# Image loads ahead of the weight loads, and a linear attention whose turns are written out for each engine

## The chip, the cores and the metric

The kernel runs on the 8 cores of one Trainium2 chip, each with 16 of the 128 images. The time is device microseconds of the slowest core, as the median of several executions. The engines are named as in the profile: PE (TensorE matmul), PEld (its weight loads), DVE (VectorE), ACT (ScalarE), POOL (GpSimd), SP (SyncE, which issues all DMAs).

## What is computed

The reference has three stages. The first makes tokens of each 64x64 image: 4x4 patches are averaged, the average is the query of an attention over the 16 pixels of its patch, and the result is projected and added.

```python
q = _ln(reduce_feats, ln_q_w, ln_q_b) @ Wq.T
kv = _ln(unf, ln_kv_w, ln_kv_b) @ Wkv.T
attn = softmax(einsum('bhpd,bhpnd->bhpn', q * scale, k))
h = reduce_feats + aggre @ proj_w.T + proj_b
```

The second adds a linear attention over the tokens (squares of centred queries and keys, normalised, `kv = k2^T v`, `v + q2 kv`, output projection). The third adds a causal attention with rotary positions and a mixture of eight experts, top 2 of each token.

## The kernel before

Each core works on 8 pairs of images (`PAIRS`), with the 2x64 channels on 128 partitions. Four stages are generator functions for each engine, and `yield` ends a turn. `take_turns` builds each engine's instruction stream by calling the generators in the order of a string: `a` is the tokenizer (`tokenize_phase`), `b` the linear attention (`linear_attention_phase`), `c` the causal attention, `d` the experts. Within an engine the instructions run in that order; between engines only semaphores order them.

**Tokenizer.** SP loads the tokenizer's weights `wsb` and constants `csb` (L215, L216), then the weights of the linear attention (L787, L788, through `load_next`), then image pair 0 in four quarters of 512 KB (L226), pair 1 (L222), the spreading constants (L228) and the later pairs. A step `t` has 8 turns `p`, one for each chunk of 512 pixels: PE makes keys of pair t (and values of an earlier pair, six turns behind) in `keys_values`, DVE multiplies them with the queries (`products`, L678). Beside it run the pixel statistics of pair t+1 (`patch_means`, L545: `mean_statistics`, `square_statistics`) and the query chain of pair t+1: `q_mean` on PE (L517), `q_centre` on DVE (L670), `q_squares` on ACT (L366), `q_var` on PE, `q_log` and `q_rsd` on ACT, `q_norm` on POOL (L279), `q_affine` on ACT (L401), `q_project` on PE, `q_copy` on ACT (L407). `logits` (L572) ends a pair's keys. The patch sums that feed `q_mean` are made by DVE for pairs 0 and 1 (`first_sums`, L722) and by POOL for the others (`rows_in_pairs` to `columns_in_fours`).

Ahead of turn 0 stands a prologue: the folding of the tokenizer's weights, the chain and both statistics of pair 0, `first_sums` of pair 1, and in pieces (`next(prepare)`) the folding of the linear attention's weights (`linear_attention_weights`, L800 to L830). In turn 0 the query chain of pair 1 begins with `q_mean(1)` at p = 1 and ends with `q_project(1)` ahead of the keys at p = 7.

**Linear attention.** Four groups of two pairs. A group goes through `transpose_in` (PE, L1057), `transposed` (ACT), `statistics` (DVE), `root_scale`'s square root (ACT), `inverse_roots`, `project` (PE, L1071), scaling of the halves by DVE (`scale_projections`, L1194) and ACT (`scale_second`), `add_bias` and `add_tokens` (POOL), `squares`, `square_sums`, `scale` (POOL), `fourths`, `products` (PE, L1080 to L1092), `products_out`, `key_norms`, `query_norms`, `fold_output`, `fold_norms`, `outputs` (PE, L1107), `finish` and `add_values` (POOL), which gives `h2`. Its turns come from one `step(t, u)` of three or four turns on each engine.

**The barrier.** The first part of the program has `a` and the first nine turns of `b` on every engine (`first_schedule`):

```python
parts = ["a"] * (1 + CHUNKS * PAIRS + 3) + list("b ab aab aab ab ab aaaaa b aa bb")
```

Then all engines meet in a barrier, the first semaphores are cleared, and the second part goes on with `b`, `c` and `d` (`FIRST_TURNS`). In the causal attention the first group goes through `statistics`, `variances`, `roots` and `rms_factor` (DVE, L1816), `use_ut`, `copy_urt` (DVE, L1887), `first_queries`, `first_keys`, `first_key_sines` (PE, L1679) and `rotate_key` to `scores` (PE, L1593).

## Time and profile before

| | us |
|---|---|
| runs, median (lowest to highest) | 540.03 (539.4 to 541.7) |
| the profiled execution's own time | 540.27 |
| its span on the slowest core | 538.2 |
| spans of the eight cores | 536.6 to 538.2 |
| PE busy, of the span | 465.9 |
| DVE, ACT, POOL busy | 369.8, 298.9, 285.9 |
| first token product (L678) starts | 28.80 |
| last sum of the tokenizer (L273) starts | 204.13 |
| first instruction of PE behind the barrier | 211.45 |
| first scores of the causal attention (L1593) | 254.86 |

All rows are of core 7, the slowest, and times in them count from the start of its span. A line gives the start, the duration, the engine, the line and the operation; `xN` is the number of records that were merged (an f32 matmul leaves two). Bracketed is how long the engine was idle before it, and what ended that.

### The profile page before, as it was taken

What the parts mean: (1) busy time and instruction counts of PE and PEld (TensorE: products, weight loads), DVE (VectorE), ACT (ScalarE), POOL (GpSimd) and SP (SyncE); (2) the same over time, 40 slices, a digit from 0 to 9 for tenths busy, and PEclk for the clock granted to TensorE, in tenths of its full rate; (3) what the DMA queues carried; (4) which work ended last, traced back from release to release, by engine and by line L of the source; (5) the groups of instructions that cost most, each with busy time, mean ns of one, the idle gap of its engine ahead of it and who ended that gap; (6) DMA issues with size and microseconds to landing.
All of it is one profiled execution on the core that took longest, in us unless ns stands there. A gap on an engine that the chain in (4) does not pass through costs nothing. (4 is left out here: it accounts for less than half of the span.)

```text
span 538.2 us, 11564 instructions; the slowest of 8 cores (536.6 to 538.2 us)
## 1 busy us (share of the span) xinstructions
PE 465.9 (87%) x4204; PEld 285.6 (53%) x4204; DVE 369.8 (69%) x712; ACT 298.9 (56%) x706; POOL 285.9 (53%) x264
## 2 busy tenths in 40 slices
PE   1699999999997976777998999998778799999997
PEld 1354554555553434656877878787633244434443
DVE  2545789888989894948696785976565664444453
ACT  3466677766834644554766485686552443444442
POOL 0058797797622332754545373756482654466550
PEclk9999999999999997757998999999788999999999
DMA  8990051340000002901040021149002336667500
GB/s 217 347 306 7 2 156 39 122 160 1 2 2 2 1 1 47 271 5 40 1 121 2 2 53 28 41 90 210 8 0 55 76 94 135 136 130 148 130 19 21
DMA packets 18951, 43.41 MB, mean 81 GB/s; under 512 B 6992, under 2 KB 7248, under 8 KB 17872
## 3 DMA queue, kind: packets, MB, share of 16 engines
q1 hardware_dynamic: 18896, 42.68, 30.6%
q8 instruction: 34, 0.56, 0.4%
q14 instruction: 21, 0.17, 0.1%
HBM read 37.30 MB, written 1.18 MB: 72 GB/s over the span
## 5 line engine op out<-in xcount | busy, mean ns | idle before, releaser
L2235 PE MATMUL bank<-h,d_wsb 64*128 64x512 f32 x176 | 88.6, 629 | 10.1 <-DVE d_hidden L2293 7.3
L2190 ACT ACTIVATE d_silu<-bank 128x512 f32<-128x512 f32 x88 | 52.4, 597 | 76.8 <-PE bank L2236 72.3
L1373 POOL TENSOR_TENSOR c_pr<-c_pr,c_rsum 128x512 f32<-128x512 f32 x48 | 50.3, 1049 | 56.7 <-DVE c_rsum L1831 56.4
L1486 ACT ACTIVATE c_pr<-bank,c_mx 128x128 f32<-128x128 f32 (+1 forms) x128 | 52.5, 427 | 35.5 <-DVE c_mx L1824 35.4
L2236 PE MATMUL bank<-d_gate_slots,d_wsb 64*128 64x512 f32 x128 | 65.4, 629 | 0.0
L2293 DVE TENSOR_TENSOR d_more_hidden<-d_silu,bank 128x512 f32<-128x512 f32 x56 | 38.4, 686 | 35.3 <-ACT d_silu L2190 35.1
L678 DVE TENSOR_TENSOR a_prod<-bank,a_q 128x512 f32<-128x512 f32 x64 | 43.9, 686 | 24.6 <-PE bank L589 23.9
L2235 PEld LDWEIGHTS bank<-h,d_wsb 64*128 64x128 f32 x176 | 29.9, 190 | 45.3 <-issue 17.9
L437 ACT ACTIVATE a_wbc<-bank 128x512 f32<-128x512 f32 x64 | 34.6, 593 | 33.8 <-PE bank L611 33.7
L2168 POOL TENSOR_TENSOR d_gate_slots<-h,d_gate_slots 128x512 f32<-128x512 f32 x32 | 41.3, 1300 | 11.4 <-DMA d_gate_slots<-gate_lines 11.4
L1824 DVE TENSOR_REDUCE c_mx<-bank 128x2 f32<-128x512 f32 (+1 forms) x48 | 32.6, 682 | 18.4 <-PE bank L1600 13.9
L686 DVE TENSOR_TENSOR a_vw<-bank,a_wbc 128x512 f32<-128x512 f32 x64 | 43.3, 677 | 1.9 <-issue 0.5
L2159 POOL TENSOR_TENSOR d_more_hidden<-d_more_hidden,d_gate_slots 128x512 f32<-128x512 f32 x18 | 22.7, 1272 | 40.8 <-DVE d_more_hidden L2293 40.7
L694 DVE TENSOR_REDUCE a_ag<-a_vw 128x32 f32<-128x512 f32 x64 | 43.2, 676 | 0.0
L2293 DVE TENSOR_TENSOR d_hidden<-d_silu,bank 128x512 f32<-128x512 f32 x32 | 21.9, 686 | 29.3 <-ACT d_silu L2190 29.3
L611 PE MATMUL bank<-a_wt,a_csb 64*64 64x512 f32 x256 | 40.6, 598 | 0.0
L1614 PE MATMUL bank<-c_csb,c_pr 128*128 128x128 f32 x192 | 30.8, 284 | 10.2 <-POOL c_pr L1373 4.5
L1600 PEld LDWEIGHTS bank<-c_kr,c_qh 128*128 128x128 f32 x256 | 32.0, 196 | 6.1 <-issue 6.0
L1600 PE MATMUL bank<-c_kr,c_qh 128*128 128x128 f32 x256 | 34.7, 279 | 0.0
L589 PE MATMUL bank<-a_x,a_w_key 64*64 64x256 f32 x256 | 32.1, 379 | 2.4 <-DVE a_vw L686 2.3
L593 PE MATMUL bank<-a_x,a_w_value 64*64 64x256 f32 x256 | 32.4, 382 | 1.9 <-DVE a_vw L686 1.9
L593 PE MATMUL bank<-a_early,a_w_value 64*64 64x256 f32 x256 | 32.6, 382 | 0.0
(241 smaller groups left out, 1145.3 us busy)
## 6 DMA issues: line engine op xcount, KB each, us to landing
a_x<-in_x SPq DMA_DIRECT2D x4, 2048.0 KB, 13.7
d_gate_slots<-gate_lines SPq DMA_DIRECT2D x16, 512.0 KB, 9.1
a_early<-in_x SPq DMA_DIRECT2D x3, 2048.0 KB, 28.3
d_gate_slots<-gate_lines SPq DMA_DIRECT2D x16, 252.0 KB
a_early<-in_x SPq DMA_DIRECT2D x4, 512.0 KB, 10.5
c_qh<-in_cc SPq DMA_DIRECT2D x4, 512.0 KB, 10.6
c_qh<-c_qc SPq DMA_DIRECT2D x16, 128.0 KB, 2.3
h<-c_ft SPq DMA_DIRECT2D x16, 128.0 KB, 2.4
```

The costliest lines, as they stand in the source:

```text
L593: last_v = nc.tensor.matmul(pV[j % 2][out_rows, o], w_value[rows, out_rows], patch_row(X[tv % BUFFERS][rows], 2 * g + r), start=True, stop ...
L678: nc.vector.tensor_tensor(by_patch(products_of(CHUNKS * t + p)), by_patch(pK[p % 2][:]), over_pixels(Q[t % 2][:, 32 * p:32 * p + 32]), ALU ...
L686: nc.vector.tensor_tensor(VW[j % 2][:], pV[j % 2][:], WBC[j % 4][:], ALU.mult).then_inc(S["vw_ready"], 1)
L694: nc.vector.tensor_reduce(AG[t % 2][:, 32 * g:32 * g + 32], by_patch(VW[j % 2][:]), AX.X, ALU.add).then_inc(S["ag_ready"], 1)
L1373: nc.gpsimd.tensor_tensor(p, p, each(RSUM[n % 4][:, 0:segments], 512 // segments), ALU.mult).then_inc(S["probs_ready"], 1)
L1486: last = nc.scalar.activation(PR[n % 4][:, o], pS[n % 3][:, o], ACT.Exp, bias=MX[n % 3][:, b:b + 1], accum_out=SUM[n % 4][:, b:b + 1])
L1600: last = nc.tensor.matmul(pS[n % 3][:, m:m + 128], q[:, i, o + 128:o + 256], k[i][:, o + 128 * kb:o + 128 * kb + 128], start=False, stop=( ...
L2168: nc.gpsimd.tensor_tensor(gates, F2[u][:], gates, ALU.mult).then_inc(S["xg_ready"], 1)
L2190: nc.scalar.activation(SG[k][:], pH1[own(t, n)][:], ACT.Silu).then_inc(S["silu_ready"], 1)
L2235: nc.tensor.matmul(pH1[own(t, n)][:], wsb[gate_rows, cols], F2[u][gate_rows, :], start=True, stop=True)
L2236: last = nc.tensor.matmul(third(t, n)[:], wsb[up_rows, cols], gated[up_rows, :], start=True, stop=True)
L2293: nc.vector.tensor_tensor(HG[(UNITS * t + n) % RING][:], SG[g % 2][:], third(t, n)[:], ALU.mult).then_inc(S["hh_ready"], 1)
```

## The change

SP issues the four quarters of pair 0 first, then the tokenizer's weights, then pair 1, and the linear attention's weights behind it. The prologue loses `square_statistics(0)`, `first_sums(1, ..)` and the pieces of `prepare`, which go into turn 0. There `q_mean(1)` moves to p = 6, `q_centre(1)` and `q_var(1)` to p = 7, and `q_norm(1)`, `q_affine(1)` and `q_project(1)` to the first turn of step 1. In the linear attention the common `step` is replaced by a list of turns for each engine. What stands ahead of the barrier differs by engine (`LAST_CHUNKS`): `project(1, 1)` and `project(2, 0)` and the scalings and bias additions that belong to them now stand behind it, `transpose_in(2)` stays ahead of it. `FIRST_TURNS` is new for all four engines. In a shortened diff:

```diff
     def sync(sp, load_next):
-        sp.dma_start(wsb[:], wpack).then_inc(S["consts_loaded"], 16)
-        sp.dma_start(csb[:, 0:A_C["spread"]], cpack[:, 0:A_C["spread"]]).then_inc(S["consts_loaded"], 16)
-        load_next(sp)
-
         def load(t):
 
             wait(sp, "v_ready", CHUNKS * (t - BUFFERS + 1))
@@ -224,7 +220,10 @@
         for k in range(4):
             rows = slice(k * PIX // 4, (k + 1) * PIX // 4)
             sp.dma_start(X[0][:, rows], x_view[0][:, rows]).then_inc(first_rows_loaded[k], 16)
+        sp.dma_start(wsb[:], wpack).then_inc(S["consts_loaded"], 16)
+        sp.dma_start(csb[:, 0:A_C["spread"]], cpack[:, 0:A_C["spread"]]).then_inc(S["consts_loaded"], 16)
         load(1)
+        load_next(sp)
...
         def step(t):
             for p in range(CHUNKS):
+                if t == 1 and p == 0:
+                    q_norm(1)
...
                 if p == 5:
-                    if has(t + 1):
+                    if has(t + 1) and t > 0:
                         q_norm(t + 1)
...
     def scalar(act, prepare_next):
         functions.load(Functions.LOGARITHM_EXPONENTIAL)
+        def fold_weights():
+            act.wait_ge(S["consts_loaded"], 32)
...
+        def fold_bias():
+            act.wait_ge(S["prep_pe"], 3)
+            act.wait_ge(S["prep_dve"], 4)
+            nc.scalar.activation(proj_bias16[:], pB0[:, 2:3], ACT.Identity, bias=proj_b16[:]).then_inc(S["prep_act"], 1)
+            act.wait_ge(S["prep_act"], 6)
+
         prepare = prepare_next(act)
...
         for h in range(4):
             squares(0, h)
         q_squares(0)
-        next(prepare)
+        fold_weights()
         q_log(0)
         q_rsd(0)
-        next(prepare, None)
         q_affine(0)
+        fold_bias()
         mean_squares(0)
         q_copy(0)
-        copy_squares(0)
 
         def step(t):
             for p in range(CHUNKS):
                     squares(t + 1, 0)
+                if t == 0 and p == 1:
+                    copy_squares(0)
                 if p == 1 and has(t + 1):
                     squares(t + 1, 1)
                     squares(t + 1, 2)
-                if p == 2 and has(t + 1):
+                if t == 0 and p in (4, 6):
+                    next(prepare, None)
+                if p == 2 and has(t + 1) and t > 0:
                     q_squares(t + 1)
                 if p == 2 and has(t - 1):
                     exponent(t - 1)
                 if p == 2 and has(t):
                     variance_guard(t)
                 if p == 3:
-                    if has(t + 1):
+                    if has(t + 1) and t > 0:
                         q_log(t + 1)
                     if has(t):
                         pixel_log(t)
                 if p == 4:
-                    if has(t + 1):
+                    if has(t + 1) and t > 0:
                         q_rsd(t + 1)
                     if has(t):
                         pixel_rstd(t)
                 if p == 5 and has(t + 1):
                     squares(t + 1, 3)
                     mean_squares(t + 1)
-                if p == 6 and has(t + 1):
+                if p == 6 and has(t + 1) and t > 0:
                     q_affine(t + 1)
                 if p == 7 and has(t + 1):
                     copy_squares(t + 1)
-                    q_copy(t + 1)
+                    if t > 0:
+                        q_copy(t + 1)
+                if t == 0 and p == 7:
+                    q_squares(1)
+                    q_log(1)
+                    q_rsd(1)
+                if t == 1 and p == 0:
+                    q_affine(1)
+                    q_copy(1)
                 yield
 
         yield
...
-        pe.wait_ge(S["prep_act"], 6)
+
+        def fold_weights():
+            pe.wait_ge(S["prep_dve"], 1)
+            nc.tensor.matmul(pV[0][:, 0:128], c("centre", 128), kv_fold[:], start=True, stop=True).then_inc(S["prep_pe"], 1)
+            nc.tensor.matmul(pB0[:, 0:1], w("wv_swapped", 128), w("lnkv_b", 1), start=True, stop=True).then_inc(S["prep_pe"], 1)
+
+        def fold_bias():
+            pe.wait_ge(S["prep_act"], 5)
+            pe.wait_ge(S["prep_dve"], 4)
+            nc.tensor.matmul(pB0[:, 2:3], proj16[:], v_bias[:], start=True, stop=True).then_inc(S["prep_pe"], 1)
+            pe.wait_ge(S["prep_act"], 6)
+
         prepare = prepare_next(pe)
...
 
         q_mean(0)
-        next(prepare)
+        fold_weights()
         q_var(0)
-        next(prepare)
         mean_statistics(0)
-        square_statistics(0)
+        fold_bias()
         q_project(0)
-        next(prepare, None)
 
         def step(t):
             for p in range(CHUNKS):
                 tv, j = value_turn(t, p)
                 if p % 2 == 0 and has(tv):
                     spread_weights(tv, j // 2)
-                if p == 7 and has(t + 1):
+                if p == 7 and has(t + 1) and t > 0:
                     q_project(t + 1)
                 if p == 0 and has(t - 3):
                     project(t - 3)
                 if has(t) or has(tv):
                     keys_values(t, p)
+                if t == 0 and p == 1:
+                    square_statistics(0)
+                if t == 0 and p in (3, 5, 7):
+                    next(prepare, None)
+                if t == 1 and p == 0:
+                    q_project(1)
                 if p == 1 and has(t - 1):
                     logits(t - 1)
-                if p == 1 and has(t + 1):
+                if p == (6 if t == 0 else 1) and has(t + 1):
                     q_mean(t + 1)
-                if p == 3 and has(t + 1):
+                if p == (7 if t == 0 else 3) and has(t + 1):
                     q_var(t + 1)
                 if p == 4 and has(t + 1):
                     mean_statistics(t + 1)
...
+        def fold_weights():
+            dve.wait_ge(S["consts_loaded"], 32)
+            nc.vector.tensor_scalar(kv_fold[:], w("wkv", 128), w("lnkv_w", 1), None, ALU.mult).then_inc(S["prep_dve"], 1)
...
 
         for k in range(4):
             first_sums(0, k)
+        fold_weights()
         q_centre(0)
-        next(prepare)
-        first_sums(1, 0)
-        first_sums(1, 1)
-        next(prepare, None)
-        first_sums(1, 2)
-        first_sums(1, 3)
 
         def step(t):
             for p in range(CHUNKS):
                     products(t, p)
-                if p == 2 and has(t + 1):
+                if t == 0 and 2 <= p < 6:
+                    first_sums(1, p - 2)
+                if t == 0 and p in (4, 6):
+                    next(prepare, None)
+                if p == (7 if t == 0 else 2) and has(t + 1):
                     q_centre(t + 1)
                 if p == 3 and has(t - 1):
...
+        yield
+        yield
+        add_bias(0, (0,))
+        yield
+        add_bias(0, (1,))
+        yield
+        yield
+        scale(0, 0)
+        add_tokens(0, 0)
+        yield
+        add_bias(1, (0, 1))
+        add_tokens(1, 1)
+        yield
+        add_values(0, 0)
+        yield
+        add_bias(2, (0, 1))
+        yield
+        scale(1, 1)
+        yield
+        scale(2, 2)
+        yield
+        add_bias(3, (0, 1))
+        add_tokens(2, 2)
+        yield
+        add_values(1, 1)
+        yield
+        scale(3, 3)
+        yield
+        add_tokens(3, 3)
+        yield
+        add_values(2, 2)
+        yield
+        add_values(3, 3)
+        yield
...
+        def root_scale(t):
+            act.wait_ge(S["v1_ready"], t + 1)
+            wait(act, "rstd_ready", t)
+            functions.load(Functions.ROOT)
+            nc.scalar.activation(SD1[:], V1[:], ACT.Sqrt, bias=eps[:]).then_inc(S["sd1_ready"], 1)
+
+        def root_norms(t, u):
+            act.wait_ge(S["nqm_ready"], t + 1)
+            wait(act, "rq_ready", t)
+            functions.load(Functions.ROOT)
+            nc.scalar.activation(SDQ[:], NQM[u % 2][:], ACT.Sqrt).then_inc(S["sdq_ready"], 1)
+            act.wait_ge(S["nkm_ready"], t + 1)
+            wait(act, "rk_ready", t)
+            functions.load(Functions.ROOT)
+            nc.scalar.activation(SDK[:], NKM[:], ACT.Sqrt).then_inc(S["sdk_ready"], 1)
+
+        yield
+        transposed(0, 0)
+        yield
+        root_scale(0)
+        scale_second(0, (0,))
+        yield
+        scale_second(0, (1,))
+        yield
+        yield
+        transposed(1, 1)
+        squares(0, 0)
+        yield
+        root_scale(1)
+        fourths(0, 0)
+        transposed(2, 2)
+        yield
+        scale_second(1, (0,))
+        yield
+        products_out(0)
+        root_scale(2)
+        root_norms(0, 0)
+        scale_second(1, (1,))
+        yield
+        scale_second(2, (0,))
+        yield
+        squares(1, 1)
+        yield
+        scale_second(2, (1,))
+        yield
+        transposed(3, 3)
+        yield
+        squares(2, 2)
+        root_scale(3)
+        yield
+        scale_second(3, (0, 1))
+        fourths(1, 1)
+        yield
+        products_out(1)
+        root_norms(1, 1)
+        yield
+        fourths(2, 2)
+        yield
+        squares(3, 3)
+        yield
+        products_out(2)
+        root_norms(2, 2)
+        yield
+        fourths(3, 3)
+        yield
+        products_out(3)
+        root_norms(3, 3)
+        yield
...
         def project(t, j):
 
-            if t == 1 and j == 1:
-                pe.wait_ge(tokens["wbc_copied"], CHUNKS * PAIRS)
-                pe.wait_ge(tokens["h1_ready"], PAIRS)
             for freed in ("qkv_ready", "second_scaled"):
                 wait(pe, freed, 2 * j if t == 0 else 4 * t if t == 1 else 4 * (t - 1) + 2 * j + 2)
...
+        yield
+        transpose_in(0, 0)
+        project(0, 0)
+        yield
+        yield
+        project(0, 1)
+        yield
+        transpose_in(1, 1)
+        yield
+        project(1, 0)
+        yield
+        transpose_in(2, 2)
+        yield
+        products(0, 0)
+        project(1, 1)
+        yield
+        fold_output(0)
+        project(2, 0)
+        outputs(0)
+        yield
+        project(2, 1)
+        transpose_in(3, 3)
+        yield
+        project(3, 0)
+        project(3, 1)
+        yield
+        products(1, 1)
+        yield
+        fold_output(1)
+        outputs(1)
+        yield
+        products(2, 2)
+        yield
+        fold_output(2)
+        outputs(2)
+        yield
+        products(3, 3)
+        yield
+        fold_output(3)
+        outputs(3)
+        yield
...
+        yield
+        statistics(0, 0)
+        yield
+        inverse_roots(0)
+        scale_projections(0, (0,))
+        yield
+        scale_projections(0, (1,))
+        yield
+        yield
+        statistics(1, 1)
+        square_sums(0)
+        yield
+        inverse_roots(1)
+        scale_projections(1, (0,))
+        query_norms(0, 0)
+        yield
+        statistics(2, 2)
+        key_norms(0)
+        scale_projections(1, (1,))
+        yield
+        fold_norms(0)
+        inverse_roots(2)
+        scale_projections(2, (0,))
+        finish(0)
+        yield
+        scale_projections(2, (1,))
+        square_sums(1)
+        statistics(3, 3)
+        yield
+        inverse_roots(3)
+        yield
+        square_sums(2)
+        key_norms(1)
+        query_norms(1, 1)
+        yield
+        fold_norms(1)
+        scale_projections(3, (0, 1))
+        finish(1)
+        yield
+        query_norms(2, 0)
+        yield
+        square_sums(3)
+        yield
+        key_norms(2)
+        fold_norms(2)
+        yield
+        finish(2)
+        query_norms(3, 1)
+        yield
+        key_norms(3)
+        yield
+        fold_norms(3)
+        yield
+        finish(3)
+        yield
...
     return np.ascontiguousarray(np.concatenate([up.reshape(128, -1), down.reshape(128, -1)], 1))
 
 
-def first_schedule():
-
-    parts = ["a"] * (1 + CHUNKS * PAIRS + 3) + list("b ab aab aab ab ab aaaaa b aa bb".replace(" ", ""))
-    return parts
-
-
-FIRST_TURNS = {"gpsimd": "bbbb cccccccccccccc bb cccccc b c b cccc b c bb cccc b ccccccc",
-               "scalar": "bbbb cccccc bb ccccccccccc bb cc b cccccc bb cc b cccccccccc",
-               "tensor": "bbbbbb cccccccccccccccc b ccc bb cccccc bb cc b cccccccccc",
-               "vector": "bbbb cccccccc b ccc b ccccccc b c b c b ccccc b c b c b cccccccccc"}
+LAST_CHUNKS = {"gpsimd": "b ab aab aab ab ab aaaaaaa",
+               "scalar": "b ab aab aab ab ab aaaab aaab",
+               "tensor": "b ab aab aab ab ab aaaaab aa",
+               "vector": "b ab aab aab ab ab aaaaaaab"}
+
+
+def first_schedule(engine):
+
+    return ["a"] * (1 + CHUNKS * PAIRS + 3) + list(LAST_CHUNKS[engine].replace(" ", ""))
+
+
+FIRST_TURNS = {"gpsimd": "bbbb cccccccccccccc b bb cccccc b c b cccc b ccccc b ccccccc",
+               "scalar": "bbbbb cccccc bb cccc b cccc bb ccc b cc b cccccc b cccccccccccc",
+               "tensor": "bbbbbb cccccccccccccccc cc b c b cccccc b cc b cccccccccc",
+               "vector": "bbb ccccccc b c b ccc b ccccc b cc b c b c b ccccc b c b c b cccccccccc"}
 
 
 def second_schedule(engine):
```

## Rows read from the trace of the kernel before

**Rows 1.** Windows of core 7 by stage, each engine's busy time and the granted clock:

```profile
204.00:211.00 7.00, 4.86 (x20) 3.17 (x20) 1.73 (x4) 1.88 (x4) 2.12 (x3) 0.61 0.00 0
211.00:216.00 5.00, 3.53 (x30) 3.12 (x30) 3.68 (x12) 3.66 (x11) 0.24 (x1) 1.00 0.55 150
...
230.00:243.00 13.00, 10.69 (x42) 8.31 (x44) 6.07 (x12) 5.87 (x17) 7.01 (x6) 0.50 0.01 2
...
247.00:254.00 7.00, 6.15 (x31) 6.15 (x31) 6.56 (x17) 2.44 (x8) 3.34 (x3) 0.52 0.00 0
```

**Rows 2.** DMA issues of the first 30 us: KB each, median us from issue to landing:

```profile
a_early<-in_x SPq DMA_DIRECT2D x4, 512.0 KB, 10.2
...
a_csb<-in_ca SPq DMA_DIRECT2D x1, 192.0 KB, 3.1
bw_csb<-in_cb SPq DMA_DIRECT2D x1, 128.5 KB, 6.3
```

**Rows 3.** Timeline of the start: start us, us, engine, line, operation, what ended the idle time:

```profile
6.61 0.59 PE L510 MATMUL bank<-a_v_bias,a_proj 128*128 128x1 f32 x2 [0.83 <-ACT a_v_bias L347]
...
15.39 2.47 DVE L722 TENSOR_REDUCE a_sum<-a_early 128x64 f32<-128x1024 f32 x2 [1.95 <-DMA a_early<-in_x]
16.64 1.06 ACT L361 ACTIVATE a_early<-a_early 128x1024 f32<-128x1024 f32 x1 [0.19 <-DMA a_early<-in_x]
...
18.00 1.12 PE L517 MATMUL bank<-a_sum,a_csb 64*64 64x256 f32 x4 [10.81 <-DVE a_sum L722]
...
19.16 0.42 DVE L670 TENSOR_TENSOR a_cen<-a_sum,bank 128x256 f32<-128x256 f32 x1 [1.30 <-PE bank L517]
...
22.29 5.02 PE L545 MATMUL bank<-a_early,a_csb 128*32 128x256 f32 x64
...
23.02 0.60 ACT L401 ACTIVATE a_xa<-a_xn,a_wsb,a_lnq_w 128x256 f32<-128x256 f32 x1 [0.24 <-POOL a_xn L279]
...
27.24 0.65 PE L517 MATMUL bank<-a_xa,a_wsb 64*64 64x256 f32 x4
...
28.80 0.69 DVE L678 TENSOR_TENSOR a_prod<-bank,a_q 128x512 f32<-128x512 f32 x1 [0.42 <-PE bank L589]
```

**Rows 4.** The same timeline in turns 0 and 1 of the tokenizer:

```profile
29.88 1.89 PE L589 MATMUL bank<-a_early,a_w_key 64*64 64x256 f32 x16
...
33.92 1.93 PE L545 MATMUL bank<-a_x,a_csb 128*32 128x256 f32 x32
...
42.84 1.92 PE L572 MATMUL bank<-a_prod,a_csb 128*32 128x512 f32 x16
...
44.79 0.65 PE L517 MATMUL bank<-a_sum,a_csb 64*64 64x256 f32 x4
```

**Rows 5.** Timeline of DVE in the even turns: one centring for each turn:

```profile
65.20 0.41 DVE L670 TENSOR_TENSOR a_cen<-a_sum,bank 128x256 f32<-128x256 f32 x1
...
84.36 0.41 DVE L670 TENSOR_TENSOR a_cen<-a_sum,bank 128x256 f32<-128x256 f32 x1
```

**Rows 6.** Timeline from the last token over the barrier to the first scores:

```profile
204.13 0.72 POOL L273 TENSOR_TENSOR h<-h,a_sum 128x256 f32<-128x256 f32 x1
...
207.13 0.88 DVE L1194 SCALAR_TENSOR_TENSOR b_qkv<-bank,b_rstd,bw_bias 128x256 f32<-128x256 f32 x2 [4.27 <-PE bank L1071]
...
208.00 1.81 PE L1071 MATMUL bank<-bw_w_all,h 64*128 64x256 f32 x8
...
211.45 0.63 PE L1080 MATMUL bank<-bw_csb,b_q2n 128*128 128x128 f32 x4 [1.64 <-PEq L2542]
...
235.07 1.06 PE L1080 MATMUL bank<-bw_csb,b_q2n 128*128 128x128 f32 x4
...
235.86 0.67 DVE L1887 COPY c_urt<-bank 128x512 f32<-128x512 f32 x1
...
239.26 4.95 PE L1679 MATMUL bank<-c_urt,c_w_in 64*128 64x512 f32 x12
...
254.86 1.05 PE L1593 MATMUL bank<-c_kr,c_qh 128*128 128x128 f32 x8
```

164 lines of the change are left out of this document (21 added, 143 removed).

## The prediction, made before the changed kernel ran

> **What bounds the kernel now.** Three views were read: the timeline of the start, the windows by stage, and the timeline around the barrier. In the even turns of the tokenizer one pair follows the other every 84.36 - 65.20 = 19.16 us [rows 5], with PE nearly always busy, so a microsecond won or lost ahead of turn 2 is still there at the last token. At the start PE waits for the sums of pair 0 until 18.00, because the last quarter of that pair lands at 16.64 [rows 3]. From the last token on nothing is full: PE is busy 4.86 of 7 us ahead of the barrier, and its granted clock changes between its two levels, 0.61 of full in 204 to 211, 1.00 in 211 to 216, 0.50 in 230 to 243 and 0.52 in 247 to 254 [rows 1]. There the order of the turns and the latencies between engines set the time. Behind the first scores at 254.86 [rows 6] the order is almost the same in both kernels, and I carry the offset found there to the end.
>
> **Part 1, the order of the loads.** In the queue 963 KB stand ahead of pair 0 now. The linear attention's two loads, 512 KB of them, go behind pair 1; the tokenizer's 450 KB go behind pair 0, and `q_mean(0)` needs them as well as the sums. So it now waits for a sum of 2499 KB and no longer for 3011 KB plus a sum on DVE. What do the 512 KB cost? The constants land at 1.20 + 3.1 = 4.3 and the last weight at 2.13 + 6.3 = 8.4 (issue times as the timeline has them, times to landing [rows 2]), 4.1 us; at the rate of the images (2048 KB from 8.4 to 16.64, 250 KB per us) they are 2.05 us. So the constants land between 12.5 and 14.6; I take 13.4, about the middle. The quarters then land some 1.5 us sooner and their sums, 2.47 us for two [rows 3], are ready by then. `q_mean(0)`: 18.00 to 13.4, a gain of 4.6 us. A row shows what such a wait hangs on: the four quarters were issued back to back and took 10.2 us in the median, the constants 3.1 [rows 2]. [...] The bytes ahead of pair 2 are the same in both kernels, so POOL's sums start as before.
>
> **Part 2, prologue and turn 0.** The matmuls of the start run at half rate although the windows call the clock 1.00 there: `q_mean(0)` takes 1.12 us, `q_mean(2)` 0.65; 64 records of L545 take 5.02 us, 32 later ones 1.93 [rows 3, 4]. The rate doubles near 25, some 7 us after PE began at 18.00. I let it double 7 us after 13.4 too.
> - From `q_mean(0)` on: 1.12, the two folding matmuls (1.0), `q_var` 1.1, `mean_statistics(0)` alone at the lower level 3.4, the bias matmul 0.59 [rows 3] with PE waiting for ACT in front of `q_project` (0.9 together), and `q_project` until the keys start 0.7: 8.2 us. The keys start at 21.6 and no longer at 27.7.
> - Turn 0 on PE: eight chunks of keys at 0.94 (1.89 for two), two statistics and the squares of pair 0 at 1.9 [rows 4], the preparation about 1.1, `q_mean` 0.5. DVE, however, now has four sums of 1.2 us [rows 3] between its products, and `q_mean(1)` waits for the last: 8 x 0.94 + 3 x 1.9 + 1.1 + 0.5 = 14.8, plus 1.7 of that wait, 16.5 us. The last keys of pair 0 end at 38.1.
> - Now the query chain of pair 1 starts behind them. Product 0.7, then centring to the affine, which take 23.02 + 0.60 - 19.16 = 4.5 us in the start [rows 3] and 4.1 at full clock, then `q_project` 0.6. PE has one chunk of keys to do in it and otherwise waits. With the second chunk 0.9 and `logits` 1.92 [rows 4], `q_mean(2)` starts 8.35 us behind the last keys: 46.4. It starts at 44.79 now [rows 4].
>
> So the 4.6 us are given back and **1.6 us** more: the chain that ran beside the keys ends on the path. I take +1.5 for the tokenizer, with -0.5 and +3 as bounds (constants at 12.5 or 14.6, the rate doubling 1.5 us sooner).
>
> **Part 3, the barrier.** Now the tokenizer's last instruction on POOL starts at 204.13, behind a bias addition of 1.3 us, and then `project(1, 1)`, `transpose_in(2)` and `project(2, 0)` run until 208.00 + 1.81 = 209.81; PE goes on at 211.45, 1.6 us later [rows 6]. With no addition in front, the last sum ends near 203.9, no engine has other work beyond that, and PE goes on near 205.5: the barrier passes **5.9 us** earlier.
>
> What was moved must now be done behind it, in front of group 0's outputs: `project(1, 1)` at 1.65 (1.81 is a pair at the lower level), `project(2, 0)` at 1.1, the scaling 0.88 [rows 6]. The `products(0)` take 2.3 us now, with four transposes at 0.63; the later group's transposes take 1.06 and its products 4.2 at the lower level [rows 1, 6]. With the clock undecided that is half of 2, 1.0 us. Sum 4.6, gain 1.3 us at `copy_urt`. A second path ends at the same place: `rms_factor(0)` on DVE stands behind `key_norms(1)` and `query_norms(1)`, which wait for PE's `products(1)`, and these wait for ACT's `fourths(1)` behind the scaling of group 3. By the same durations `copy_urt` starts between 233 (full clock) and 236 (lower), against 235.86 now [rows 6]; the middle agrees with the 1.3.
>
> Behind `copy_urt`, `first_queries` waited for `products(2)` from 236.53 to 239.26 [rows 6]; now these come behind the keys. The queries gain 2.7 us, but `key_norms(2)` and `fold_norms(2)` stand in front of the rotation of the keys on DVE and wait for the products. I give half to the path: 1.3, with 0 and 2.7 as bounds. SP's loads for `c` start with the barrier and stay hidden; POOL's `add_values(1)` moves little.
>
> **The sum.** +1.5 - 1.3 - 1.3 = -1.1 us. The profiled execution took 540.27, so 539.2; on the median of 540.03 that is 538.9.
>
> **Rivals.**
> - *The barrier's gain is kept* (faster). If PE stands at the higher level from the barrier on, `copy_urt` gains 2.7 and the scores another 2.7 or more, since everything from the queries to the scores but DVE's part halves: 1.5 - 5.4 gives 536, and up to 533.5 if DVE alone sets that stretch. For it: 0.50 and 0.52 in the two stretches leave much to win [rows 1]. Against: PE now idles from its last projection to 205.5.
> - *Slower: group 0 waits for group 1.* Place: `rms_factor(0)` behind `key_norms(1)` on DVE. If PE runs the products at the lower level, both gains behind the barrier vanish, and `products(3)` in front of the scores adds 1.3; with a start that loses 2: 543.3. It decides once `products(1)` end later than about 230. For it: the clock was 0.61 ahead of the barrier with PE busy two thirds of the time [rows 1], and it will be busy less there. By the Trainium skill (TensorE: Matmul & The Clock Gate, "The HAM clock gate") a halved rate is the state of an idle PE and activity lifts it; by that rule this rival is likelier than the rows alone make it.
> - *The start is a gain too.* If `first_sums(1, ..)` do not delay `q_mean(1)` and the constants come at 12.5, the tokenizer ends 1 us earlier and the total is 536.3. Against: DVE's time in turn 0.
> - *The loads do not come sooner.* If the four quarters are as slow behind an empty queue, the start loses 6 us: 545. Against: the constants' 3.1 us [rows 2].
>
> **How the numbers follow.** Forecast 0.40 (537.3 to 541), barrier kept 0.24, slower 0.20, start a gain 0.14, loads no sooner 0.02. About 0.5%, 2.7 us, is what a measurement of this kernel can tell from no change. Faster than 537.3: the second case, and most of the fourth, 0.35. Slower than 542.7: most of the slow cases, 0.20. Within: 0.45. The range is 534 to 543.3; it takes in the slower case's time and leaves out the ends of the second. The likeliest case alone spans 537.3 to 541.
>
> **What would show it.** Right: `q_mean(0)` at 13.4, first product near 22.5, last keys of pair 0 near 38, PE idle behind them while POOL and ACT finish the chain, the steady turns still 19.16, last sum of the tokenizer near 205.4, PE behind the barrier near 207, `copy_urt` near 236, first scores near 253.8. Wrong: `q_mean(2)` ahead of 44.8, a tokenizer that ends before 204, or first scores before 251 or behind 257.

## The result, and the profile after

The changed kernel took 546.2 us (median of 4 runs, 546.0 to 547.7); the kernel before, on the same chip, 540.3 (539.4 to 541.7). The ratio is 1.010, with a 95% interval of 1.007 to 1.013: 5.9 us slower in the medians, where I had forecast 1.1 us faster. Some executions have a slower state in which half of the chip runs at a lower clock, and ratios are of the others alone (two of the four here, 546.0 and 546.15). The profiled execution took 546.0. Before, the eight spans lay within 1.6 us; now they lie within 8.8, and the time is that of the slowest. The profile's list of the cores, in part:

```profile
core 0: 540.3 us, clock 0.949
core 6: 543.8 us, clock 0.944
core 7: 536.0 us, clock 0.961
```

Core 6 is the slowest. Its PE, from the start to turn 1 (columns as in [rows 3]):

```profile
13.96 1.12 PE L538 MATMUL bank<-a_sum,a_csb 64*64 64x256 f32 x4 [13.96 <-DMA a_csb<-in_ca]
20.84 1.89 PE L610 MATMUL bank<-a_early,a_w_key 64*64 64x256 f32 x16
31.50 1.08 PE L610 MATMUL bank<-a_early,a_w_key 64*64 64x256 f32 x8
36.17 1.12 PE L538 MATMUL bank<-a_sum,a_csb 64*64 64x256 f32 x4 [3.59 <-DVE a_sum L749]
37.22 3.64 PE L566 MATMUL bank<-a_early,a_csb 128*32 128x256 f32 x32
40.79 1.84 PE L610 MATMUL bank<-a_early,a_w_key 64*64 64x256 f32 x8
44.37 0.65 PE L538 MATMUL bank<-a_csq,a_csb 64*64 64x256 f32 x4 [1.73 <-ACT a_csq L371]
47.47 0.65 PE L538 MATMUL bank<-a_xa,a_wsb 64*64 64x256 f32 x4 [1.59 <-ACT a_xa L406]
```

`q_mean(0)` waits for the constants and starts 4.0 us earlier than in [rows 3]. The keys start at 20.84, 6.9 us earlier. Up to here the start goes as forecast. Then `q_mean(1)` waits 3.59 us for the sums, and the matmuls behind it run at half rate: 3.64 us for the squares' 32 records, 1.93 in [rows 4]. The wait is 2.2 to 3.9 us on the eight cores, with `q_mean(1)` at 35.3 to 37.1. On core 0 it starts as late as on core 6, behind a shorter wait, and at the full rate:

```profile
36.07 0.65 PE L538 MATMUL bank<-a_sum,a_csb 64*64 64x256 f32 x4 [2.30 <-DVE a_sum L749]
```

What DVE of core 6 does meanwhile, and POOL beside it:

```profile
29.71 1.21 DVE L749 TENSOR_REDUCE a_sum<-a_x 128x64 f32<-128x1024 f32 x1
30.84 0.94 DVE L838 TENSOR_SCALAR bw_w_out<-bw_wsb 128x64 f32<-128x64 f32 x1
31.70 0.27 DVE L841 TENSOR_REDUCE bw_b_mean<-bw_wsb 128x2 f32<-128x128 f32 x1
32.00 1.09 DVE L843 SCALAR_TENSOR_TENSOR bw_bias<-bw_b_mean,bw_wsb 128x128 f32<-128x128 f32 x1
33.02 1.25 DVE L845 COPY bw_bias<-bw_wsb 128x64 f32<-128x64 f32 x1
34.92 1.20 DVE L749 TENSOR_REDUCE a_sum<-a_x 128x64 f32<-128x1024 f32 x1
```

```profile
29.22 5.00 POOL L243 TENSOR_TENSOR a_pool<-a_x 128x512 f32<-128x512 f32 x4 [1.60 <-DMA a_x<-in_x]
```

Between the third and the fourth sum stand five small instructions of the linear attention's preparation, 3.6 us from the first to the last, and one product. The windows of core 6 (busy us and records of PE, PEld, DVE, ACT, POOL, then the granted clock) show both losses:

```profile
27.00:36.00 9.00, 5.58 (x59) 2.64 (x58) 8.96 (x12) 4.99 (x10) 6.88 (x6) 0.97 1.00 340
36.00:45.00 9.00, 7.09 (x50) 2.99 (x52) 2.36 (x7) 1.01 (x2) 0.00 (x0) 0.65 0.29 111
209.00:216.00 7.00, 4.47 (x22) 4.49 (x24) 2.65 (x7) 1.54 (x5) 2.00 (x2) 0.54 0.45 103
216.00:223.00 7.00, 7.00 (x30) 5.02 (x32) 2.94 (x11) 3.61 (x11) 2.54 (x2) 0.50 0.96 260
223.00:230.00 7.00, 3.77 (x29) 2.68 (x30) 6.20 (x11) 2.36 (x6) 5.84 (x7) 0.98 0.73 253
230.00:237.00 7.00, 3.33 (x16) 2.93 (x16) 5.82 (x16) 4.69 (x12) 2.09 (x2) 0.51 0.00 1
237.00:244.00 7.00, 5.19 (x22) 4.46 (x21) 4.22 (x13) 2.90 (x10) 4.02 (x4) 0.50 0.00 0
```

DVE is full in 27 to 36 while PE is busy for 5.58 of 9 us, and PE's clock falls behind that. In 36 to 45 the granted clock is 0.65 on core 6, 0.81 to 0.85 on five others (1, 2, 3, 4, 7), and 1.00 on cores 0 and 5. The last token sum starts at 209.15 here, at 206.1 on core 0; before it was 202.9 to 204.4 on all cores.

The barrier on core 6, PE ahead of and behind it, then the slowest and a quick core at `rms_factor(0)` and `copy_urt` (core 7):

```profile
207.90 0.65 PE L538 MATMUL bank<-a_ag,a_proj 64*64 64x256 f32 x4 [2.35 <-DVE a_ag L721]
211.53 1.08 PE L1145 MATMUL bank<-bw_csb,b_q2n 128*128 128x128 f32 x4 [2.98 <-PEq L2650]
```

```profile
239.64 0.20 DVE L1919 RECIPROCAL c_rr<-c_sdm 128x8 f32<-128x8 f32 x1
244.04 0.69 DVE L1990 COPY c_urt<-bank 128x512 f32<-128x512 f32 x1 [0.22 <-PE bank L1745]
```

```profile
235.28 0.20 DVE L1919 RECIPROCAL c_rr<-c_sdm 128x8 f32<-128x8 f32 x1
239.68 0.69 DVE L1990 COPY c_urt<-bank 128x512 f32<-128x512 f32 x1 [0.22 <-PE bank L1745]
```

The last sum and the first scores of core 6:

```profile
209.15 0.73 POOL L272 TENSOR_TENSOR h<-h,a_sum 128x256 f32<-128x256 f32 x1 [3.92 <-ACT h L429]
258.42 1.05 PE L1696 MATMUL bank<-c_kr,c_qh 128*128 128x128 f32 x8
```

From the last sum to PE behind the barrier it takes 2.4 us, 7.3 in [rows 6]. From the last sum to the first scores it is 49.3 us on core 6 (258.42 - 209.15) and 45.7 on core 7, against 50.7 in [rows 6]. So core 6, against core 7 of before, lost 5.0 us in the tokenizer, gained 1.5 in the transition (five cores gained 1.5 to 2.0, three others 5) and lost 2.0 behind the scores (285.4 to the end, 283.3 before): 5.6 in sum.

The 8.8 us between the cores are made in three places. The last centring of the tokenizer (L697) starts within 3.0 us on all cores (144.8 to 147.8), the transition takes 45.5 to 49.3 us, and the stretch behind the first scores 279.3 to 285.4, where it was 283.2 to 285.4 before. The last one is the largest, and nothing here explains it: in experiments 3, 4, 6 and 8 too single cores need 279 to 280 us for it and others 5 to 6 us more.

### The profile page after: what moved, and what is told of

Read it like the earlier page. It is cut to its first block and busy times, and to the rows that moved or that the text cites. A ratio compares the mean times of both kernels' runs of the same rounds, so it can differ in the third digit from the quotient of the medians.

```text
span 543.8 us, 11560 instructions; the slowest of 8 cores (535.0 to 543.8 us)
## 1 busy us (share of the span) xinstructions
PE 468.5 (86%) x4197; PEld 284.2 (52%) x4204; DVE 372.2 (68%) x712; ACT 299.0 (55%) x706; POOL 286.3 (53%) x264
## 3 DMA queue, kind: packets, MB, share of 16 engines
HBM read 37.30 MB, written 1.18 MB: 71 GB/s over the span
## 5 line engine op out<-in xcount | busy, mean ns | idle before, releaser
L2396 DVE TENSOR_TENSOR d_more_hidden<-d_silu,bank 128x512 f32<-128x512 f32 x56 | 38.4, 686 | 37.1 <-ACT d_silu L2293 36.9
L1927 DVE TENSOR_REDUCE c_mx<-bank 128x2 f32<-128x512 f32 (+1 forms) x48 | 32.5, 681 | 17.2 <-PE bank L1703 13.7
L610 PE MATMUL bank<-a_early,a_w_key 64*64 64x256 f32 x256 | 32.8, 386 | 0.0
```

The lines of the kernel that those rows point to most:

```text
L610: last_k = nc.tensor.matmul(pK[p % 2][out_rows, o], w_key[rows, out_rows], patch_row(X[t % BUFFERS][rows], 2 * p + r), start=True, stop=True)
L2396: nc.vector.tensor_tensor(HG[(UNITS * t + n) % RING][:], SG[g % 2][:], third(t, n)[:], ALU.mult).then_inc(S["hh_ready"], 1)
```

## The experiments

Each was timed in 3 rounds against the kernel before (540.8 or 540.9 us in these calls); ratios are to that kernel, with their 95% intervals. The kernel after stands at 1.010 (1.007 to 1.013). Where cores are compared, it is in one profiled execution of each kernel.

### 1. The start alone

The kernel before with all edits to the loads, the prologue and turn 0, and none behind them.

> The kernel before with the new order of the loads, the new prologue and the new turn 0 alone; the linear attention's turns and the barrier as before. My theory: the loss of the change is made in turn 0. q_mean(1) waits some 3.6 us for DVE's sums, the last centring of the tokenizer (141 to 142 us before) comes at 145 to 148, and the total is 3 to 6 us above the kernel before: 543 to 546. Rival one: the start costs only the +1.5 us of the prediction and the loss is made behind the barrier: 541 to 542. Rival two: the start is lost only in company with the new barrier: no difference from before.

Ratio 1.013 (1.006 to 1.021), 550.5 us. The last centring of the tokenizer comes at 144.3 to 148.3 us, as after; before it was 140.7 to 142.1. The loss is made in the start: my theory. By the ratio it is 7.2 us, more than the forecast 3 to 6, but the four executions differ (544.7, and 550.2 to 551.2). In the profiled one, of 550.2, cores 2 and 7 take 288.7 us from the first scores to the end and the others 279.8 to 284.8; without these two its longest span is 542.6, 4.4 us above that of before, as forecast. The two have a granted clock of 0.78 to 0.82 in 390 to 450, among the experts, where core 0 has 0.89 and 0.94; what lowers it there stays open.

### 2. The turns and the barrier alone

> The kernel before with the written-out turns and the earlier barrier alone; loads, prologue and turn 0 as before. My theory: PE goes on 2.4 us behind the last sum and no longer 7.3, of which the work moved behind it takes back most; the total is 1 to 3 us below the kernel before, 537 to 539. Rival one: the transition is itself the loss, since rms_factor(0) stands behind key_norms(1) and PE runs at the lower level: 541 to 544. Rival two: the whole 4.9 us are kept: 535.

Ratio 0.9985 (0.997 to 1.000), 540.1 us: a gain of 0.8 us, short of the 1 to 3 expected. The 4.9 us at the barrier are there on every core (2.4 us from the last sum to PE). From the last sum to the first scores it is 49.0 to 50.8 us on five cores and 45.5 to 45.7 on cores 2, 6 and 7; before it was 48.5 to 50.9. The slow cores set the time, and keep little or nothing. Neither rival holds. PE of core 0 where the time goes:

```profile
223.80 1.11 PE L1119 MATMUL bank<-bw_csb,b_q2n 128*128 128x128 f32 x4 [3.40 <-POOL b_k2n L914]
228.44 2.08 PE L1126 MATMUL bank<-b_k2n,b_qkv 128*128 128x128 f32 x8 [3.52 <-ACT b_k2s L1016]
230.31 1.71 PE L1131 MATMUL bank<-bw_csb,b_k2s 128*128 128x1 f32 x8
232.96 1.09 PE L1139 MATMUL bank<-bw_w_out,b_kvd 128*128 128x64 f32 x4 [0.94 <-DVE b_nkm L1225]
```

Two waits of 3.4 and 3.5 us, and each matmul behind them takes about twice as long as at the higher level (2.08 and 1.71 against 1.16 and 0.95 in experiment 7).

### 3. DVE's preparation moved out of turn 0

```diff
-                if t == 0 and p in (4, 6):
+                if t == 1 and p in (1, 3):
                     next(prepare, None)
```

(and PE's last piece of it from turn 0, p = 7, to turn 1, p = 5)

> The kernel after, with DVE's eight preparing instructions of the linear attention's weights moved out of turn 0 into turn 1, behind the centring of pair 1. Theory: they are what q_mean(1) waits for (2.2 us of them and a product stand in front of the last sum of pair 1). The wait of PE falls from 3.6 to under 1 us, the matmuls behind it stay at the higher level on all cores, and the total is 2.5 to 5 us below the kernel after. Rival one: the sums themselves, not the preparation, set it (1.2 us each between the products): the wait stays at 2 us or more and the total gains 1 us or less. Rival two: the chain from centring to q_project, which is exposed either way, takes up what is won: nothing.

Ratio 1.0044 (1.003 to 1.006), 542.9 us: 3.0 us below the kernel after by the ratio, 3.3 in the medians, and the intervals don't touch. PE of core 6:

```profile
33.40 0.65 PE L538 MATMUL bank<-a_sum,a_csb 64*64 64x256 f32 x4 [0.28 <-DVE a_sum L749]
38.49 0.65 PE L538 MATMUL bank<-a_csq,a_csb 64*64 64x256 f32 x4 [1.57 <-ACT a_csq L371]
41.60 0.65 PE L538 MATMUL bank<-a_xa,a_wsb 64*64 64x256 f32 x4 [1.59 <-ACT a_xa L406]
```

The wait falls from 3.59 to 0.28 us, and the clock is 1.00 in 36 to 45 on all eight cores. The last centring comes at 141.9 to 144.0, some 1.6 us later than before in the mean of the cores. The preparation was the step that my sum lacked. That the 1.6 is also the sum's figure for the start is in part luck: the sum has them at `q_mean(2)`, where it is 0.6 in the mean (44.1 to 45.7 against 43.6 to 44.8); the rest is lost behind it.

### 4. rms_factor(0) ahead of group 1's norms

```diff
-"vector": "bbb ccccccc b c b ccc b ccccc b cc ...
+"vector": "bbb ccccccc b c ccc b b ccccc b cc ...
```

> The kernel after, with rms_factor(0) on DVE in front of key_norms(1) and query_norms(1) instead of behind them. Theory: it starts near 235 in place of 239.6 on the slow cores, POOL's multiplication and the norms of group 2 behind it come 4 us sooner, and the first scores gain 1 to 3 us on these cores, since PE's transposes for the keys still stand behind outputs(1). Rival one: copy_urt is set by PE's own order (outputs(1) first) and nothing moves but POOL: under 0.5 us. Rival two: the whole 4 us are won.

Ratio 1.0066 (1.004 to 1.009), 544.1 us; the interval overlaps that of the kernel after. The reciprocal starts 25.6 us behind the last sum on core 0 and no longer 30.2, but `copy_urt` comes 35.7 us behind it (34.6 after) and the first scores 50.0 (48.9). The expected 1 to 3 us at the scores don't come, and rival one holds for the path: PE's own order puts the transposes for `copy_urt` behind `outputs(1)`. The 2 us in the total are not explained by it, and may be none.

### 5. PE kept busy in the wait of turn 0

```diff
+                if t == 0 and p == 6:
+                    for k in range(10):
+                        nc.tensor.matmul(pV[0][:, 256:512], c("centre", 128), X[0][:, 256 * k:256 * k + 256], start=True, stop=True)
```

> The kernel after, with ten matmuls of 128 x 256 put in front of q_mean(1) on PE, whose results nobody reads, so that PE is busy while DVE finishes the sums of pair 1. It tells the clock's part of the loss from the wait's part, since the wait for the sums stays. Theory: the fall of the granted clock in 36 to 45 us (0.65 to 0.85 on six cores) comes from PE's idle 3.6 us. With them filled all cores keep 1.00 there, the last centring comes near 145 on every core as on the two cores that kept their clock, and the slowest cores gain 1.5 to 2.5 us: 1 to 2.5 us below the kernel after in total. Rival: the fall comes from something else (the drain behind the start, DVE's and POOL's load), the clock falls all the same, and the fillers at the lower level delay q_mean(1) by 1 to 4 us.

Ratio 1.0088 (1.007 to 1.010), 545.8 us: not to be told from the kernel after, so the expected 1 to 2.5 us don't show. The trace is clearer. PE of core 6:

```profile
33.39 4.58 PE L669 MATMUL bank<-a_early,a_csb 128*128 128x256 f32 x20
37.90 0.65 PE L538 MATMUL bank<-a_sum,a_csb 64*64 64x256 f32 x4
38.48 1.93 PE L566 MATMUL bank<-a_early,a_csb 128*32 128x256 f32 x32
46.26 0.65 PE L538 MATMUL bank<-a_xa,a_wsb 64*64 64x256 f32 x4 [1.59 <-ACT a_xa L406]
```

The clock stays at 1.00 in 36 to 45 on all eight cores, and the last centring comes at 146.4 to 146.8 on all eight cores, spans 542.0 to 542.6. From `q_mean(1)` to `q_project(1)` it is 8.4 us here and 11.3 after: the clock cost core 6 2.9 us. The last sum ended at 37.30, so the fillers held `q_mean(1)` back by some 0.6 us, and by up to 1.4 on other cores: in the mean the last centring comes no earlier than after (146.5 and 146.2). So the wait lowers the clock, and the lower clock adds to the differences between the cores. On core 6 wait and clock weigh about the same: against experiment 3 `q_mean(1)` comes 2.8 us later (36.17 and 33.40), and from there to `q_project(1)` it takes 3.1 us more (11.3 and 8.2). By the Trainium skill ("TensorE: Matmul & The Clock Gate", Part 1, on the HAM clock gate) an idle PE is put at half rate and activity lifts it; the two traces agree, 0.65 behind PE's idle 3.59 us and 1.00 with the wait filled.

### 6. Sums and query chain one chunk earlier

On top of experiment 3: `first_sums(1, k)` at p = 1 to 4, `q_mean(1)` and `q_centre(1)` at p = 5, `q_var(1)` behind the squares.

> The kernel after, with DVE's preparation moved into turn 1 as in the experiment before, DVE's sums of pair 1 one chunk of keys earlier (turns 1 to 4), and the query chain of pair 1 begun behind the sixth chunk of keys on PE and no longer the seventh, with q_var(1) behind the squares. Theory: what is lost in the start is the order of turn 0 and not the new loads. The chain from centring to q_project then runs beside two chunks of keys and the squares, the last centring comes at 141 to 142 in place of 143 with the preparation late and 146 after, and the total is 1 to 2 us below the kernel with the preparation late, near the kernel before. Rival: pair 1 lands too late for earlier sums, or ACT and POOL become the chain's limit (POOL is in the sums of pair 2 then, 5 us): no gain over the preparation late.

Ratio 0.9972 (0.996 to 0.999), 539.6 us: 3.3 us below experiment 3 (3.9 by the ratio), more than expected, and 1.3 us below the kernel before in the medians (1.5 by the ratio). PE of core 6:

```profile
31.84 0.65 PE L539 MATMUL bank<-a_sum,a_csb 64*64 64x256 f32 x4
38.27 0.65 PE L539 MATMUL bank<-a_xa,a_wsb 64*64 64x256 f32 x4 [0.74 <-ACT a_xa L406]
```

`q_mean(1)` waits for nothing, the chain takes 6.4 us with a wait of 0.74 in it, and the last centring comes at 139.0 to 140.9. That is 1.6 us earlier than before in the mean of the cores. But the last centring varies between executions of one start: its mean is 140.6 to 140.9 with the old start in experiments 2, 7 and 8, and 140.0 to 140.7 with this one in experiments 10 to 12. So the new loads and prologue, once turn 0 is in the right order, are worth some 0.6 us, which agrees with the ratios (1.5 us below the kernel before here, of which experiment 2 has 0.8).

### 7. PE kept busy at products(1), old start

On top of experiment 2, six matmuls of 128 x 256 ahead of `products(1)` and six behind its transposes.

> The kernel with the new turns and the new place of the barrier alone (old start), with six matmuls of 128 x 256 in front of products(1) on PE and six more between its transposes and its products, whose results nobody reads. PE idles there 3.2 and 3.6 us and then runs at 0.50 on most cores. Theory: what is given back behind the barrier is the clock's: kept busy, PE stays at the higher level into copy_urt and the queries, and the first scores come 2 to 5 us earlier on the slow cores (252 to 248): 1.5 to 4 us in total. Rival one: the clock is low for another reason and the fillers at the lower level (0.85 each, 10 us for twelve) delay products(1) by 1.5 to 3 us. Rival two: the waits are on POOL, ACT and DVE, so a faster PE gives under 1 us.

Ratio 0.9960 (0.995 to 0.997), 538.6 us, 1.4 below experiment 2 in the ratio. Windows of core 6:

```profile
223.00:230.00 7.00, 4.66 (x31) 3.98 (x29) 5.73 (x16) 4.41 (x13) 2.09 (x2) 1.00 0.02 4
230.00:237.00 7.00, 4.84 (x19) 3.52 (x20) 5.00 (x15) 3.45 (x10) 6.46 (x6) 0.51 0.00 0
```

The products run at the higher level, and with the waits of 0.9 to 1.3 us that follow them the clock falls again, ahead of the queries. The gain of 1.4 us is a little under the lower end of the 1.5 to 4 of the theory.

### 8. Keys' transposes ahead of outputs(1), old start

On top of experiment 2: `rms_factor(0)` as in 4, `scale_projections(3)` ahead of `key_norms(1)`, `use_ut` and `copy_urt` ahead of `fold_output(1)` and `outputs(1)`.

> The kernel with the new turns and the new place of the barrier alone (old start), with rms_factor(0) in front of key_norms(1) on DVE, the scaling of group 3 in front of it too, and the transposes for the first keys and copy_urt in front of fold_output(1) and outputs(1). Theory: group 0 then waits for nothing of group 1; copy_urt comes near 234 in place of 238 on the slow cores, the first scores 2 to 4 us earlier, and the total is 2 to 4 us below the kernel before. Rival: products(2) and the norms of group 1 and 2, which are pushed back by it, set the first scores: 1 us or less below the kernel with the new turns alone.

Ratio 0.9990 (0.997 to 1.001), 540.0 us: nothing against experiment 2. On core 0 `copy_urt` comes at 234.5 in place of 237.9 and the first scores at 254.7 in place of 252.2. Over all cores it is 47.4 to 51.4 us from the last sum to the first scores, 45.5 to 50.8 in experiment 2. The rival holds: what is pushed back is needed for the first scores too.

### 9. The old loads in the new program

> The kernel after with the order of the loads of before (the tokenizer's and the linear attention's weights ahead of the first pair), all the rest as after. It tells what the new order of the loads is worth in the new program. Theory: q_mean(0) starts at 17.5 to 18.5 and no longer near 14, the sums of pair 1 stay where they are or move by 1 us, and since turn 0 has the wait for them in it, half or more of the 4 us is covered: the total is 1 to 4 us above the kernel after. Rival: pair 1 and the sums set the start alone, and the order of the loads is worth nothing: within 0.5 us of the kernel after.

Ratio 1.0136 (1.011 to 1.016), 548.5 us, by the ratio 1.9 us above the kernel after, with overlapping intervals. The last centring comes at 147.2 to 150.0 (144.8 to 147.8 after). `q_mean(0)` starts at 15.96 to 17.53 on the eight cores, on all but one ahead of the expected 17.5, released by the sum of the last quarter as before. After it is 13.6 to 14.2; with the old loads and the old prologue it is 17.1 to 18.1 before and 16.0 to 18.2 in experiments 2, 7 and 8. So with the old loads `q_mean(0)` starts alike under either prologue, and the 3 to 4 us at `q_mean(0)` are the loads'. Of the 3.0 us against after (16.8 and 13.8 in the mean) 2.1 are left at the last centring: a third is covered by the wait in turn 0, not half or more.

### 10. PE kept busy up to the barrier

On top of experiment 6, in `project` of the last pair (`keep_busy(n)` issues n matmuls of 128 x 256 from `h1` into bank 4, which nobody reads):

```diff
+            if t == PAIRS - 1:
+                pe.wait_ge(S["wbc_copied"], CHUNKS * PAIRS)
+                keep_busy(5)
             pe.wait_ge(S["ag_ready"], CHUNKS * t + CHUNKS)
...
+            if t == PAIRS - 1:
+                keep_busy(6)
```

> The kernel with the preparation late and the sums early (the one near 539.5), with five matmuls of 128 x 256 in front of PE's wait for the last values of the tokenizer and six behind its last projection, whose results nobody reads: PE is idle there for 2.35 and 3.0 us and begins behind the barrier at 0.50 on seven of eight cores, where it is busy 7.00 of 7 us in 209 to 216. Theory: PE stands at the higher level from the barrier on, the stretch up to the end of project(3) shrinks by 2 to 5 us, and the total falls by 2 to 4 us, to 536 to 538. Rival one: the clock is set by something that fillers don't change, and the barrier is only delayed: 0 to 2 us more. Rival two: the won time is waited off behind project(3), for POOL and ACT: under 1 us.

Ratio 0.9898 (0.987 to 0.992), 535.1 us: 4.0 us below experiment 6 by the ratio, the most that was expected, and 1% below the kernel before. Windows of core 6 without the fillers (experiment 6) and of core 0, one of the two slowest, with them:

```profile
202.00:209.00 7.00, 5.93 (x28) 5.42 (x28) 1.94 (x6) 1.63 (x6) 1.27 (x1) 0.50 0.68 152
209.00:216.00 7.00, 7.00 (x36) 5.10 (x36) 3.95 (x12) 3.29 (x8) 3.47 (x3) 0.65 0.96 281
```

```profile
202.00:209.00 7.00, 5.37 (x38) 4.71 (x38) 2.84 (x8) 2.06 (x6) 2.00 (x2) 1.00 0.27 62
209.00:216.00 7.00, 6.83 (x54) 4.86 (x50) 5.83 (x16) 5.59 (x15) 5.25 (x5) 1.00 0.97 238
```

Without them PE is full and at half rate: this stretch is bound by PE. With them it stands at 1.00. The first and the last matmuls of the stretch on core 6, without and with them:

```profile
203.07 1.09 PE L1148 MATMUL bank<-bw_csb,b_q2n 128*128 128x128 f32 x4 [2.98 <-PEq L2653]
215.84 2.00 PE L1139 MATMUL bank<-bw_w_all,h 64*128 64x256 f32 x16
```

```profile
204.36 0.63 PE L1157 MATMUL bank<-bw_csb,b_q2n 128*128 128x128 f32 x4 [1.63 <-PEq L2662]
212.29 2.00 PE L1148 MATMUL bank<-bw_w_all,h 64*128 64x256 f32 x16
```

From the barrier to the last projections it is 12.8 us without and 7.9 with them. From the last sum to the first scores it is 45.5 to 45.7 us on all eight cores; it was 48.8 to 49.3 on seven of them in experiment 6. The clock in 202 to 209 is 1.00 on all eight cores, and 0.50 or 0.51 on those seven without the fillers. The fillers delay the barrier: PE goes on 3.8 us behind the last sum of core 6 (200.5), 2.4 without them, and gets back 4.8.

### 11 and 12. The parts together

Experiment 6 with 4 and 7, and the same with the fillers of 10.

> The same start (preparation late, sums early) with rms_factor(0) in front of key_norms(1) and the twelve fillers in and ahead of products(1), both of which had gained by themselves (some 2 us on the kernel after and 1.5 us on the old start). Theory: the parts add, since they act in different stretches: 536 to 537.5. Rival: rr and fillers win the same wait, and the sum is that of the larger one: 538.

> Everything that gained, together: preparation late, sums early, rms_factor(0) in front, fillers in the tokenizer's tail and in and ahead of products(1). Theory: 533 to 536, below both kernels. Rival: with the fillers in the tail PE comes to products(1) earlier and waits longer there, so the six fillers ahead of it no longer cover its wait and the clock falls all the same behind them: no better than the better one of the two runs with one kind of fillers.

Ratios 0.9954 (0.994 to 0.997) and 0.9913 (0.988 to 0.995), 538.0 and 535.7 us. The first is 1.0 below experiment 6, with overlapping intervals: its rival, not the sum of the parts. The second is no better than experiment 10, as its rival has it, though on four cores the first scores come 44.2 to 44.3 us behind the last sum (45.6 there; 45.8 to 45.9 on the other four here): the 1 us at the scores is not seen in the total. The best kernel is that of experiment 10.

## Why the prediction was wrong

- **Part 1, the loads: right.** `q_mean(0)` at 13.96 against 13.4, between the bounds 12.5 and 14.6, released by the constants. Experiment 9 shows that it is the loads' doing.
- **Part 2, the prologue: as forecast or better.** 6.9 us to the keys on core 6 and 8.1 on core 0, against 8.2; the first statistics took 2.6 us on core 6 and 3.6 on core 0, against 3.4.
- **Part 2, turn 0: the step that failed.** It was "DVE, however, now has four sums of 1.2 us between its products, and `q_mean(1)` waits for the last", with 1.7 us for the wait. I counted the preparation at 1.1 us on PE and left out DVE's share of it, which stands in front of the last sum. It took 3.6 us on core 6 (30.84 to 34.40) and 2.3 on core 0, and the wait was 3.59. With it gone (experiment 3) the wait is 0.28: the four sums alone hold PE up less than I had. From the first keys to the end of the last keys of pair 0 I had 16.5 us; it is 21.8 on core 6, 17.6 on core 0 and 15.6 in experiment 3. The chain behind them was right: 8.1 us to `q_mean(2)` against 8.35 (its parts add up to 8.2). DVE was full in this stretch, and the list of instructions on its side was there to be added up.
- **The same step, a second term.** Three small instructions of the preparation took 0.19, 0.29 and 0.19 us before, with POOL idle. DVE of the kernel before, core 7:

```profile
19.50 0.19 DVE L812 TENSOR_SCALAR bw_w_out<-bw_wsb 128x64 f32<-128x64 f32 x1
19.91 0.29 DVE L817 SCALAR_TENSOR_TENSOR bw_bias<-bw_b_mean,bw_wsb 128x128 f32<-128x128 f32 x1
20.12 0.19 DVE L819 COPY bw_bias<-bw_wsb 128x64 f32<-128x64 f32 x1
```

  Now they take 0.94, 1.09 and 1.25 on core 6, beside POOL's four additions of 1.25 us. The reduction between them stays at 0.27, and on core 0, where the additions end at 33.91, the copy at 33.98 takes 0.18. By the Trainium skill ("SBUF — State Buffer", "Who interferes with whom") VectorE in a two-port mode, or with two SBUF operands, and GpSimd exclude each other for a whole instruction; the trace agrees, for the three that became slow and for the reduction that is spared.
- **Part 2, the clock.** I let the clock fall nowhere in turn 0, since PE had little idle time in my sum. With 2.2 to 3.9 us idle it fell on six of eight cores and cost up to 2.9 us. The forecast +1.5 for the tokenizer, taken at the last sum as in the prediction, was +2.0 and +2.2 on the cores that kept their clock and +2.8 to +5.0 on the others; with the preparation gone it is -0.9 to +1.2.
- **Part 3, the barrier: 4.9 us and not 5.9**, since PE goes on 2.4 us behind the last sum's start.
- **Part 3, behind the barrier: right at `copy_urt` for the quick cores, not for the slow.** I had the stretch from PE's return to `copy_urt` grow by 4.6; it grew from 24.4 to 29.0 on core 7, and to 32.5 on core 6, where PE ran at 0.50 to 0.54 in four of the five windows of 209 to 244. The queries' part, 1.3 with 2.7 as its bound, was too small: from `copy_urt` to the scores it is 14.3 us, 19.0 in [rows 6]. In sum -1.5 on core 6 and -5 on core 7 against -2.6.
- **Behind the first scores: not level.** I carried the offset at the scores to the end, since the order there is almost the same. On core 6 the rest took 2.0 us more than before (285.4 against 283.3), on core 2 4.1 less. Already before, cores 2 and 5 had their first scores 16.5 us behind `copy_urt` and not 19, and 285.2 to 285.4 us behind them: a gain at the first scores need not reach the end. So the 5.6 us between core 6 and [rows 6] are +5.0 in the tokenizer (forecast +1.5), -1.5 in the transition (-2.6) and +2.0 behind it (0).
- **The slowest core.** I forecast one core's time. With the clock at stake at three places the cores part, and the time is that of the worst. Experiment 2 shows it: three cores take 45.5 us or little more for the stretch behind the last sum, five take 49 to 51, and the total moves by 0.8.
- **The slower rival** had the place right: `rms_factor(0)` starts behind `query_norms(1)` at 239.64 with its input ready at 234.8. Its price was wrong: experiments 4 and 8 take it away and the first scores come no earlier. What it shares with the truth is the lower level of the clock.
- **The start's rival** said that the sums would not delay `q_mean(1)`: that is experiment 6, which gives it what it asked for; the tokenizer then gains some 0.6 us, as worked out there, against the 1 us of the rival.
- **The loads' rival** has a sum that does not come out: 6 us lost in the start with the -2.6 behind it give 543.4, not 545.

## What to carry to other kernels

When a queue of small work is moved into a loop, write out each engine's list for that turn and add it up, the helpers on the side too: what decides is the instruction that stands in front of the one somebody waits for, not the engine's load. Where PE idles for some microseconds and then has a stretch in which it is full, count the stretch at both levels of its clock, for the slowest core; matmuls without a use, placed in the wait ahead of such a stretch, can be worth more than they cost (here 4 us in the total for eleven of them, which put the barrier off by 1.4). They are no cure for the wait itself: ten of them in turn 0, 0.6 us or more too long, won nothing that the total shows. Early data is worth only what the turn behind it can use.

## What the hardware showed that I had not expected

- PE idle for 2.2 to 3.9 us in turn 0 left the cores of one program at different granted clocks in 36 to 45 (1.00, 0.85, 0.81, 0.65). The two that kept 1.00 are those with the shortest waits, but the length alone does not decide: in experiment 1 it is 0.81 on core 3 behind a wait of 2.66 us and 1.00 on core 4 behind 2.70. With the wait filled the eight spans lie within 0.6 us, where they spread over 8.8; that the later differences follow from this first one is not shown.
- A copy of 128 x 64 took 1.25 us on DVE beside POOL's additions, and 0.18 and 0.19 without them.
- The granted clock fell on two cores of experiment 1 even in 390 to 450, among the experts, and they took 3.9 to 8.9 us longer behind the first scores than the others. No run here explains it.
